# Local layers: token shifts and norm floor written as maxima along an axis, the feed-forward shift in two steps, its affine step and the gelu table load moved

**Trace summary.** One profiled execution on the slowest core, in us unless ns is written; L12 is line 12 of the kernel. 1 busy time (PEld: TensorE's weight loads), 2 busy tenths in 40 slices (PEclk: granted clock), 3 DMA queues, 4 the chain that ended last, 5 costly groups with the idle time before them and its releaser, 6 DMA issues. The chain is left out here.

```text
span 3026.1 us, 69362 instructions
## 1 busy us (share of the span) xinstructions
PE 2702.7 (89%) x27218; PEld 1712.9 (57%) x27218; DVE 2111.0 (70%) x4017; ACT 1946.4 (64%) x5223; POOL 1646.9 (54%) x1893
## 2 busy tenths in 40 slices
PE   5996999999999999999999999999699977986995
PEld 2553766666666666666666666666234434542552
DVE  3765888888888888888888888887255345745763
ACT  3444877788877877787778877778323333544343
POOL 0523877777777777777777777776133003300520
PEclk8898999999999999999999999999789987988797
DMA  2001100010001000100010000000000000000000
GB/s 100 2 2 45 47 16 15 15 52 15 16 15 45 22 15 16 45 22 15 15 45 23 14 15 16 23 16 14 7 1 1 1 1 1 2 1 0 1 2 14
DMA packets 35645, 55.64 MB, mean 18 GB/s; under 512 B 7168, under 2 KB 32640, under 8 KB 33792
## 3 DMA queue, kind: packets, MB, share of 16 engines
q1 hardware_dynamic: 35328, 51.29, 5.4%
HBM read 25.05 MB, written 1.05 MB: 9 GB/s over the span
## 5 line engine op out<-in xcount | busy, mean ns | idle before, releaser
L1161 POOL TENSOR_TENSOR l_qk<-l_ta,l_tb 128x256 f32<-128x256 f32 x768 | 541.1, 738 | 324.9 <-DVE l_tb L1232 324.9
L675 POOL TENSOR_SCALAR qmr<-q_all,cf 128x256 fp32r<-128x256 f32 x128 | 116.0, 924 | 675.1 <-SPq L476 346.8
L1177 POOL TENSOR_TENSOR l_qk<-l_qk,l_rn 128x512 f32<-128x512 f32 x384 | 404.6, 1074 | 132.2 <-DVE l_rn L1257 132.2
L1057 ACT ACTIVATE l_pr<-st,l_mn 128x128 f32<-128x128 f32 x1152 | 354.9, 383 | 166.0 <-DVE l_mn L1218 166.0
L707 DVE TENSOR_REDUCE mrow<-ring 128x2 f32<-128x512 f32 x512 | 324.4, 684 | 191.7 <-PE ring L523 183.3
L1168 POOL TENSOR_TENSOR l_pr<-l_pr,l_rs 128x512 f32<-128x512 f32 x384 | 392.0, 1044 | 12.9 <-DVE l_rs L1247 12.9
L660 ACT ACTIVATE pt<-st 128x512 f32<-128x512 f32 x384 | 200.2, 600 | 287.4 <-PE st L558 287.4
L1236 DVE TENSOR_REDUCE l_n<-l_sq 128x8 f32<-128x512 f32 x384 | 249.2, 659 | 24.8 <-ACT l_sq L1066 23.2
L548 PE MATMUL st<-qm,k_all 32*128 32x512 f32 x1024 | 219.6, 663 | 0.0
L1218 DVE TENSOR_REDUCE l_mn<-st 128x4 f32<-128x512 f32 x288 | 188.7, 683 | 31.0 <-PE st L918 30.9
L523 PE MATMUL ring<-ktr,qmr 32*128 32x256 f32 x1024 | 197.0, 393 | 13.9 <-POOL qmr L675 11.4
(11 more groups left out here) (233 smaller groups left out, 6481.4 us busy)
## 6 DMA issues: line engine op xcount, KB each, us to landing
l_vm<-l_v SPq DMA_DIRECT2D x192, 96.0 KB, 2.0
l_wa<-in_wa SPq DMA_DIRECT2D x6, 2048.0 KB, 9.5
l_vm<-l_v SPq DMA_DIRECT2D x192, 32.0 KB, 1.9
l_wf<-in_wf SPq DMA_DIRECT2D x6, 580.5 KB, 4.0
w<-in_w SPq DMA_DIRECT2D x1, 2752.0 KB, 15.6
cf<-in_cf SPq DMA_DIRECT2D x1, 1123.0 KB, 17.6
x<-in_xT SPq DMA_DIRECT2D x1, 1024.0 KB, 4.8
ctxT<-in_ctxT SPq DMA_DIRECT2D x1, 1024.0 KB, 8.2
```

The source lines that it names most:

```text
L1057: ins = act.activation(t.pr[:, u, hh, c, tile, :], bank(g, f"R{hh}", k)[:, x * P:(x + 1) * P], ACT.Exp, scale=-1.0, bias=t.mn[:, u, hh, x: ...
L1161: ins = pool.tensor_tensor(halves[0][:, :, x], halves[1][:, :, x], halves[2][:, :, 1 - x], ALU.add)
L1177: pool.tensor_tensor(part, part, t.rn[:, :, 4 * x:4 * x + 4].unsqueeze(3).broadcast_to([P, 2, 4, LHD]), ALU.mult).then_inc(qk_normed, 1)
```

**Timings so far.**

- median of 3 runs: 3030.14 us
- the profiled execution, its span: 3027.85 us, 3026.1 us
- busy share of the span, PE / DVE / ACT / POOL: 89% / 70% / 64% / 54%
- 800 to 1200 us of the trace: busy PE, DVE, ACT, POOL: 375.51, 325.49, 318.14, 296.47 us of 400
- granted TensorE clock in that stretch: 1.00 of full
- lag 3 (timeline): L1268, L1269, then the minima L1218 start at: 1067.97, 1068.40, 1069.60 us
- lag 6 (timeline): L1212, L1213, L1253 to L1257, L1274, then L1218 start at: 1016.11, 1017.33, 1017.65, 1018.16, 1018.62 us
- ACT at lag 7 (timeline): table load L1136, then the copy of v L1082 start at: 1025.95, 1027.25 us

**Task.**

```python
def shift_tokens(t):                       # the upper 64 features come from the token before
    a, s = jnp.split(t, 2, -1)
    s = jnp.pad(s, ((0, 0), (1, 0), (0, 0)))[:, :-1]
    return jnp.concatenate([a, s], -1)

def l2norm(t):
    return t / jnp.maximum(jnp.linalg.norm(t, axis=-1, keepdims=True), 1e-12)

def attn_layer(x, Wqkv, qs, ksc, Wo):      # 16 heads of 64
    q, k, v = heads(x @ Wqkv)
    q, k = l2norm(q) * qs, l2norm(k) * ksc # then rotated, windows of 32, softmax of 64 keys
    ...
    return out @ Wo

def ffn_layer(x, g, bln, W1, b1, W2, b2):
    mu = x.mean(-1, keepdims=True)
    var = ((x - mu) ** 2).mean(-1, keepdims=True)
    xn = (x - mu) / jnp.sqrt(var + 1e-05) * g + bln
    a, gate = jnp.split(xn @ W1 + b1, 2, -1)
    return a * gelu(gate) @ W2 + b2

for i in range(6):
    x = attn_layer(shift_tokens(x), ...) + x
    x = ffn_layer(shift_tokens(x), ...) + x
```

**Change tried.** The copies of `shift` and `shift_chunk` become `tensor_reduce` with `max` over a new last axis of length one. The floor of the squared norms, a `tensor_scalar` with `max` in place, becomes a `tensor_reduce` with `max` over a last axis of length two: its first half is written by the sums of squares, its second half holds 1e-24 from one memset. `shift_chunk` does its lower 64 partitions at lag 3 and its upper 64 at lag 4, both now ahead of `refine`; TensorE's centering at lag 4 waits for both. `gain_and_bias` goes from lag 6, behind `refine`, to lag 7, ahead of `refine`. ScalarE's load of the gelu table goes behind the copies of v and of the summed values.

```diff
--- before.py
+++ after.py
@@ -986,7 +986,7 @@
                 mm.then_inc(out_filled, 1)
 
             def center(N, q):
-                pe.wait_ge(f_shifted, q + 1)
+                pe.wait_ge(f_shifted, 2 * q + 2)
                 pe.matmul(ffn_bank(N), g.f("center"), t.fs[:, :], start=True, stop=True).then_inc(centered, 1)
 
             def mean_square(N, q):
@@ -1132,12 +1132,12 @@
                     turned_to_sbuf(N + 1, N + 1)
                 if N + AHEAD < STEPS:
                     inverse_norms(N + AHEAD)
-                if chunk_at(N, 7) is not None:
-                    act.preload_act_table_set(GELU)
                 if N + AHEAD < STEPS:
                     values_to_sbuf(N + AHEAD, N + AHEAD)
                 if 1 <= N <= STEPS:
                     sums_to_sbuf(N - 1, N - 1)
+                if chunk_at(N, 7) is not None:
+                    act.preload_act_table_set(GELU)
                 feed_forward(N)
 
             for N in range(-AHEAD, STEPS + 2 * GROUPS):
@@ -1209,8 +1209,10 @@
                 b = s % NB
                 if s >= NB:
                     dve.wait_ge(updated, 4 * (s // NB - 1) + b // 2 + 1)
-                dve.tensor_copy(t.xs[0:64, :], g.y[0:64, cols(b, SEQ)])
-                dve.tensor_copy(t.xs[64:P, 1:SEQ], g.y[64:P, bass.ds(b * SEQ, SEQ - 1)]).then_inc(shifted, 1)
+                for dst, src in ((t.xs[0:64, :], g.y[0:64, cols(b, SEQ)]),
+                                 (t.xs[64:P, 1:SEQ], g.y[64:P, bass.ds(b * SEQ, SEQ - 1)])):
+                    ins = dve.tensor_reduce(dst, src.unsqueeze(2), AX.X, ALU.max)
+                ins.then_inc(shifted, 1)
 
             def minima(N, k):
                 dve.wait_ge(rows_ready, N + 1)
@@ -1233,11 +1235,11 @@
 
             def sum_squares(N, j):
                 dve.wait_ge(ring_act, 3 * N + j + 1)
-                dve.tensor_reduce(t.n2[:, j, :], heads(t.sq[:, j, :]), AX.X, ALU.add).then_inc(sq_reduced, 1)
+                dve.tensor_reduce(t.sums[:, j, :, 0], heads(t.sq[:, j, :]), AX.X, ALU.add).then_inc(sq_reduced, 1)
 
             def floor_norms(N):
                 dve.wait_ge(sq_reduced, 2 * N + 2)
-                dve.tensor_scalar(t.n2[:, :, :], t.n2[:, :, :], 1e-24, None, ALU.max).then_inc(n2_ready, 1)
+                dve.tensor_reduce(t.n2[:, :, :], t.sums[:, :, :, :], AX.X, ALU.max).then_inc(n2_ready, 1)
 
             def reciprocals(N, k):
                 dve.wait_ge(exps_done, 2 * N + 2)
@@ -1262,11 +1264,15 @@
                 dve.tensor_tensor(ys, ys, g.sm[:, 0:SEQ], ALU.add).then_inc(y_added, 1)
 
             def shift_chunk(N, q):
-                dve.wait_ge(y_added, 2 * q + 2)
+
                 src = g.y[:, cols(q % 4)].rearrange("p (b s) -> p b s", b=2)
                 dst = t.fs[:, :].rearrange("p (b s) -> p b s", b=2)
-                dve.tensor_copy(dst[0:64], src[0:64])
-                dve.tensor_copy(dst[64:P, :, 1:SEQ], src[64:P, :, 0:SEQ - 1]).then_inc(f_shifted, 1)
+                if chunk_at(N, 3) is not None:
+                    dve.wait_ge(y_added, 2 * q + 2)
+                    dst, src = dst[0:64], src[0:64]
+                else:
+                    dst, src = dst[64:P, :, 1:SEQ], src[64:P, :, 0:SEQ - 1]
+                dve.tensor_reduce(dst, src.unsqueeze(len(src.shape)), AX.X, ALU.max).then_inc(f_shifted, 1)
 
             def gain_and_bias(N, q):
                 dve.wait_ge(wf_loaded, 16 * (q // 4) + 16)
@@ -1286,8 +1292,8 @@
                 dve.scalar_tensor_tensor(out=ys, in0=ffn_bank(N), scalar=b2, in1=ys,
                                          op0=ALU.add, op1=ALU.add).then_inc(updated, 1)
 
-            def feed_forward(N):
-                for lag, work in ((3, shift_chunk), (6, gain_and_bias), (7, gates), (8, update)):
+            def feed_forward(N, parts):
+                for lag, work in parts:
                     if chunk_at(N, lag) is not None:
                         work(N, chunk_at(N, lag))
 
@@ -1308,9 +1314,10 @@
                 if N + AHEAD + 2 < STEPS and (N + AHEAD) % GROUPS == 3:
                     dve.wait_ge(filled, 3 * (N + AHEAD) + 3)
                     shift((N + AHEAD) // GROUPS + 1)
+                feed_forward(N, ((3, shift_chunk), (4, shift_chunk), (7, gain_and_bias)))
                 if 0 <= N + AHEAD < STEPS:
                     refine(N + AHEAD)
-                feed_forward(N)
+                feed_forward(N, ((7, gates), (8, update)))
 
             shift(0)
             for N in range(-AHEAD, STEPS + 2 * GROUPS):
@@ -1337,6 +1344,7 @@
         self.ta = tmp("l_ta", [P, 2, C], F32)
         self.tb = tmp("l_tb", [P, 2, C], F32)
         self.n2 = tmp("l_n2", [P, 2, 8], F32)
+        self.sums = tmp("l_sums", [P, 2, 8, 2], F32)
         self.lnv = tmp("l_lnv", [P, 2, 8], F32)
         self.rn = tmp("l_rn", [P, 2, 8], F32)
         self.nw = self.lnv
@@ -1372,6 +1380,7 @@
         @block.vector
         def _(dve):
 
+            dve.memset(t.sums[:, :, :, :], 1e-24)
             dve.memset(t.xs[:, :], 0.0)
             dve.memset(t.fs[:, :], 0.0).then_inc(zeroed, 1)
             dve.wait_ge(zeroed, 1)
```

**Effect.** Run time went down by 2.7%.

The kernel after takes 2950.04 us (median of 5 runs, 2944.04 to 2954.22), the one before 3031.9 us in the same comparison (5 runs): ratio 0.9725, 95% interval 0.9709 to 0.9741. That is 81.9 us less; the prediction said 67 us less, 2963 us, with a range of 2940 to 2994. The span of the profiled execution fell from 3026.1 to 2948.3 us, at a mean granted clock of 0.951 both times.

What follows compares the result with a forecast made beforehand. TensorE was taken to set the pace in the local layers, busy 375.5 of 400 us. Savings of 3.15 us per chunk, less 0.2 and 0.15 given back, net 2.8 us in 24 chunks, 67 us: 2963 us, range 2940 to 2994.

Steps and rivals of the forecast that it cites:

- the step of the gelus: TensorE's wait for v behind the table load, 0.6 us per chunk saved; about 0.2 us given back by gain and bias.
- The rival of slow reductions: Reductions over an axis of one cost 2.5 us per 512 columns, about 1.5 us more per chunk, 3065 us; slower 0.04.
- The step of the feed-forward shift: The shift holds the minima back and the product behind them waits 1.4 us each, 32.5 us in 23 times.
- The two steps with a sequence shift: Sequence shift with gain and bias makes TensorE wait 0.35 us each, 7.7 us in 22 times, counted as saved.
- The 0.3 us for the shifted tokens: The wait for the shifted tokens adds 0.3 us to the saving on TensorE per chunk.
- The 0.5 us for k's copy: TensorE's wait for k's copy, 0.37 us in disturbed steps and 0.20 in others: some 0.5 us saved for three steps.
- Given back at the centering: The second half of the feed-forward shift now stands before the centering and costs 0.15 us per chunk.
- The floor lies in ScalarE's slack and counts little: The 0.3 us gained on the floor of the squared norms lies in ScalarE's slack and counts little.
- Moving gain and bias: Saving counted with the sequence shift, 0.35 us each; standing right before the pairs, behind a GpSimd instruction, gives back about 0.2 us.

**Why the prediction held, and where it was short.**

**The main cause.** The minima on VectorE start each step's loop of minima, exponentials, copies and products. Ahead of them stood fp32 copies and a floor that waited for GpSimd's scaling of the probabilities: 1197 ns for a copy of 64x256 elements and 525 ns for a floor of 16. With that scaling cut to one column in 128 and VectorE left as it was, they took 279 and 174 ns, and the kernel 2964.8 (one run) instead of 3027.25 us. Written as maxima over an axis they take 401 and 186 ns beside the full scaling. The forecast called this wait and it was right; of the time, the reductions alone, without any move, gave 46.7 us (3029.2 to 2982.52), the moves alone (the shift in two steps and the new places) 8.0 us (to 3021.21), both 81.9 us. In the period of a chunk that is 1.96, 0.28 and 3.40 us: the rest, 1.16 us, exists only when both are there, chiefly at the centering, where the moves alone lose 1.00 us and with the reductions 0.22, and in the step of the gelus, where the moves alone lose 0.48 us.

The Trainium skill, "SBUF — State Buffer", section "Who interferes with whom", says that a copy or `tensor_scalar` in a two-port mode and a GpSimd instruction lock each other out of a shared port pair for a whole instruction, whichever comes second, while `tensor_reduce` on trn2 never contends. The trace agrees: 1197 against 279 ns for the copy, and for the reduction of 512 elements 659 ns beside the full scaling and 658 beside the thin one.

**The rival of slow reductions fell.** The strongest way to slower was that a reduction over an axis of one costs several times a copied element, 2.5 us per 512 columns. It takes 668 ns for 64x512 and 401 for 64x256. The estimates of 0.65 us for a half of the feed-forward shift, 0.35 for a half of the sequence shift and 0.2 for the floor were near the measured 0.67, 0.40 and 0.19. The Trainium skill, "VectorE: DVE Perf Modes", section "Rules for kernel authors", calls `tensor_reduce` the slowest operation of VectorE and advises restructuring on a hot path. Undisturbed that is so here, 416 ns against 291 for 64x255 elements; in place beside GpSimd the slower operation won.

**The sum, term by term, per chunk.** It gave 2.8 us net and 3.40 were measured.

- The step of the feed-forward shift: 1.4 us of waiting and some 0.17 of the copy of k, about 1.57; measured 1.65. Splitting the shift over two steps and putting it ahead of `refine` matter most: with the reductions alone this step wins 0.24 us, with the moves alone 1.30, since two pieces no longer stand ahead of one step's minima.
- The two steps with a sequence shift were forecast at about 1.0 us together (0.35 of waiting, two thirds of 0.5, and 0.3 for the shifted tokens); measured 0.50 and 0.96. This is the mis-sized term. The 0.35 us was TensorE's matmul wait for the exponentials (7.7 us in 22 times). The same wait is also on the weight load ahead of the product, with 12.9 us in 22 times, 0.59 each; for the other product it is 38.0 us in 23 against 32.5, or 1.65 us each, what that step won. Neither row is the cost by itself: here the longer was nearer, while the weight loads' waits for v, 1.42 us each before, 0.89 with the reductions alone and 0.55 with the table load put back, cost 0.86, 0.33 and nothing. The distance between equal instructions of two steps gives it. The 0.3 us for the shifted tokens has no wait behind it: the products waited for them 0.9 us in all, in 5 times, and the weight loads 0.2 us each (8.2 us in 42), no longer than the 0.24 us of the same line where nothing is waited for (47.9 us in 197). The 0.5 us for k's copy came out smaller: that wait fell from 53.4 to 45.6 us, 0.33 a chunk.
- Given back at the centering: 0.15 forecast, 0.22 measured.
- The step of the gelus: 0.6 won at the wait for v, 0.2 given back, 0.4 net; measured 0.50. The number nearly holds, but by luck. The wait for v cost more than 0.6 us: with all of it gone and gain and bias in its old place, this step takes 13.54 us in place of 14.40, 0.86 less. And the forecast credited it to the table load alone. The reductions alone give 0.53 us of it, since the quicker floor lets the inverse norm, and the copy of v behind it, come earlier. With them in place the other 0.33 us goes when the table load moves, or when gain and bias moves, which lets the products start later than v needs. So with the load alone put back the kernel takes 2951.36 us, within the spread of the 2950.04 us with it moved.
- "The floor lies in ScalarE's slack and counts little" is the step that failed most. In the kernel before, ScalarE had no slack there: it waited for the floor in every step, 0.57 us in the step of the gelus.

```profile
ACT l_lnv L1087 <- DVE l_n L1240: 67.9, 192, 1.2
```

With only the floor put back to a `tensor_scalar` the changed kernel takes 2976.36 us, 0.9834 of before in place of 0.9725, and a chunk 1.23 us more. In six of the eight steps it costs nothing (0.01 us at most); in the step of the centering it costs 0.24 us, since the second half of the shift stands behind it. The other 0.97 us come in the step of the gelus: the floor ends when GpSimd's first scaling instruction ends, and gain and bias behind it then stands behind the second, 1266 instead of 843 ns, with the pairs of products waiting (31.0 us in 23 times against 9.1).

- Moving gain and bias: put back to where it was, behind `refine`, the kernel takes 2950.68 us. It loses 0.33 us ahead of the minima and wins 0.36 at the pairs. The forecast had counted it on the winning side with the sequence shift and 0.2 us on the other. The two cancel only because the table load has moved too: with the load in its old place the pairs must wait for v as long as for gain and bias. Read from the steps, the two moves of the load and of gain and bias are worth 0.29 us a chunk together, an estimate of 7 us of the 82 (24 times 0.29), and each alone is worth as much; no kernel with just these two put back was run.

**What to carry to other kernels.**

Compare the mean of each VectorE copy and `tensor_scalar` with the same form undisturbed; where it ends with a GpSimd instruction, write it in a kind that doesn't stop there, even if that is slower by itself, and begin with the small ones, since the first to stop decides which GpSimd instruction the next one meets. Put work that need not be early into a wait that is there anyhow, here ahead of `refine`, but price moves and kinds together: alone the moves gave 8 us of 82. When one edit put back changes nothing, another may cover the same wait: put back both before calling them worthless. Take a step's cost from the distance between equal instructions of two steps, not from one engine's row of waits.

**What the runs showed of the hardware that was not expected.**

- Small operations with two inputs in SBUF stop behind GpSimd too. The first operation of `refine`, 16 elements, takes 175 ns with GpSimd's scaling cut to one column in 128, 327 on average before and 653 after the change, where it comes earlier and stands longer behind the second scaling instruction. The Trainium skill, "SBUF — State Buffer", section "Who interferes with whom", names this case: two SBUF inputs against a GpSimd instruction that reads SBUF. The trace agrees, and the kernel after still carries it: in a step with the first half of the feed-forward shift the operation starts at 1035.26 us and runs 0.91 us, to 1036.17, GpSimd's pair of scalings ends at 1036.14, and the minima follow `refine` at 1036.51.
- Gain and bias, 128x512, took 541 ns behind `refine` and 843 ns in the new place even with the fast floor, since it now stands behind the first scaling instruction: at 994.28 us it starts beside the pair that runs from 993.83 to 996.06, whose first ends near 994.95, and it ends at 995.15.
- A reduction over an axis of length one has no price of its own that shows: 401 ns for 256 columns and 668 for 512 on 64 partitions, 1.04 ns for each further column, worked out as (668 - 401) / 256; the count of outputs costs little, as 512 elements take 659 ns into 8 outputs and 668 into 512.
